# Adjacency residual block: the transposed pieces are added onto K by the load itself, issued by GpSimd

### What is the reference?

```python
Ws = 0.5 * (W + jnp.swapaxes(W, -1, -2))
A = jax.nn.sigmoid(U @ U.T)
K = Ws * A[None, :, :]
deg = jnp.maximum(K.sum(axis=-1), EPS)
d = jax.lax.rsqrt(deg)
K = K * d[:, :, None] * d[:, None, :]
y = w_scale * jnp.einsum('bnm,bmc->bnc', K, x)
x = _layernorm(x + y, axis=-1)
```

### Which lines change?

The lower chunks are no longer loaded into buffers. GpSimd's queue issues a DMA that adds them onto the upper chunk in K (`accum_op=ALU.add`), after the upper chunk has landed. VectorE's 25 additions, the four L buffers and SyncE's waits for them are gone. GpSimd issues the 25 adding loads in the order of the chunks, and between them does the scaling of row t once it has issued the chunk that is `Z_LAG` = 2 behind the row's last one. VectorE waits for the adding load before it multiplies, and makes each degree right behind the row's last multiplication.

```diff
--- before.py
+++ after.py
@@ -28,8 +28,10 @@
 """
 
 
-
-DEGREE_LAG = (0, 1, 0, 1, 0, 1, 0, 1, 0, 1, 0, 1, 0, 1, 0, 0)
+DEGREE_LAG = (0,) * 16
+
+
+Z_LAG = 2
 
 PART_ENDS = (8, 14)
 
@@ -133,7 +135,6 @@
     def count_to(items, c):
         return sum(i <= c for i in items)
 
-    NL = 4
     NPART = 2 + NG
 
 
@@ -149,7 +150,6 @@
 
         K = sb("K", [P, T, N])
         A = sb("A", [P, a_width])
-        L = sb("L", [P, NL, MOST_BLOCKS * P])
 
         left = sb("left", [P, N], f32r)
         right = sb("right", [P, N], f32r)
@@ -221,7 +221,7 @@
         right_made_dve = sem("right_made_dve")
         bank_filled = sem("bank_filled")
         bank_emptied = sem("bank_emptied")
-        dve_added = sem("dve_added")
+        chunk_added = [sem(f"chunk_added{c}") for c in range(NCH)]
         chunk_multiplied = sem("chunk_multiplied")
         deg_summed = sem("deg_summed")
         deg_made = sem("deg_made")
@@ -256,10 +256,6 @@
                 w = P * (j1 - j0)
                 sp.dma_start(K[:, t, blocks(j0, j1)],
                              upper[flat_at[c]:flat_at[c + 1]].rearrange("(p m) -> p m", m=w)).then_inc(chunk_loaded[c], 16)
-                if c >= NL:
-                    sp.wait_ge(dve_added, c - NL + 1)
-                sp.dma_start(L[:, c % NL, 0:w],
-                             lower[flat_at[c]:flat_at[c + 1]].rearrange("(p m) -> p m", m=w)).then_inc(chunk_loaded[c], 16)
 
             sp.dma_start(UN[:, :, :], U[:, :, :]).then_inc(u_loaded, 16)
             for c in range(NCH):
@@ -294,6 +290,14 @@
             pool.memset(eps_ln[:, :], EPS_LN).then_inc(const_made, 1)
             pool.wait_ge(const_made, CONSTS)
 
+            def add_lower(c):
+
+                t, j0, j1 = CHUNKS[c]
+                pool.wait_ge(chunk_loaded[c], 16)
+                pool.dma_start(K[:, t, blocks(j0, j1)],
+                               lower[flat_at[c]:flat_at[c + 1]].rearrange("(p m) -> p m", m=P * (j1 - j0)),
+                               accum_op=ALU.add).then_inc(chunk_added[c], 16)
+
             def scale_row(t):
                 pool.wait_ge(deg_made, t + 1)
                 pool.tensor_tensor(r[:, t:t + 1], deg_c[:, t:t + 1], minus_half[:, 0:1], ALU.pow).then_inc(r_made, 1)
@@ -304,7 +308,13 @@
                     pool.wait_ge(x_loaded[1], 16)
                 pool.tensor_tensor(Z[:, t, :], X[:, t, :], r[:, t:t + 1].broadcast_to([P, C]), ALU.mult).then_inc(z_made, 1)
 
-            for t in range(T):
+            done = 0
+            for c in range(NCH):
+                add_lower(c)
+                while done < T and last_chunk[done] + Z_LAG <= c:
+                    scale_row(done)
+                    done += 1
+            for t in range(done, T):
                 scale_row(t)
             pool.wait_ge(ws_loaded, 16)
             pool.tensor_tensor(s_out[:, :], r[:, :], ws.broadcast_to([P, T]), ALU.mult).then_inc(s_made, 1)
@@ -396,12 +406,6 @@
             dve.wait_ge(bank_filled, QUARTER_FILLS[0] + 1)
             dve.tensor_copy(right[0:UR, 0:Q], bank(QUARTER_FILLS[0])[UR:2 * UR, :]).then_inc(right_made_dve, 1)
 
-            def add(c):
-                t, j0, j1 = CHUNKS[c]
-                own = K[:, t, blocks(j0, j1)]
-                dve.wait_ge(chunk_loaded[c], 32)
-                dve.tensor_tensor(own, own, L[:, c % NL, 0:P * (j1 - j0)], ALU.add).then_inc(dve_added, 1)
-
             def row_sum(c):
                 t = CHUNKS[c][0]
                 n = sum(u == t for u, _, _ in CHUNKS[:c])
@@ -413,7 +417,7 @@
                 own = K[:, t, blocks(j0, j1)]
                 at = a_at(t) + P * (j0 - t)
                 dve.wait_ge(bank_emptied, fills_before_mult(c))
-                dve.wait_ge(dve_added, c + 1)
+                dve.wait_ge(chunk_added[c], 16)
                 dve.tensor_tensor_reduce(out=own, in0=own, in1=A[:, at:at + P * (j1 - j0)], scale=1.0, scalar=0.0,
                                          op0=ALU.mult, op1=ALU.add,
                                          accum_out=row_sum(c)).then_inc(chunk_multiplied, 1)
@@ -426,17 +430,12 @@
                 dve.wait_ge(deg_summed, t + 1)
                 dve.tensor_scalar(deg_c[:, t:t + 1], deg[:, t:t + 1], 2.0 * EPS_DEG, None, ALU.max).then_inc(deg_made, 1)
 
-
-            degree_at = [2 * last_chunk[t] + 2 + DEGREE_LAG[t] for t in range(T)]
+            degree_at = [last_chunk[t] + DEGREE_LAG[t] for t in range(T)]
             done = 0
             dve.wait_ge(const_made, CONSTS)
             for c in range(NCH):
-                add(c)
-                while done < T and degree_at[done] <= 2 * c + 1:
-                    degree(done)
-                    done += 1
                 multiply(c)
-                while done < T and degree_at[done] <= 2 * c + 2:
+                while done < T and degree_at[done] <= c:
                     degree(done)
                     done += 1
             for t in range(done, T):
```

### Where does the old version spend its time?

One profiled execution on the slowest core, in us unless ns is written; L12 is line 12 of the kernel. 1 busy time (PEld: TensorE's weight loads), 2 busy tenths in 40 slices (PEclk: granted clock), 3 DMA queues, 4 the chain that ended last, 5 costly groups with the idle time before them and its releaser, 6 DMA issues.

```text
span 90.6 us, 1401 instructions; the slowest of 8 cores (85.5 to 90.6 us)
## 1 busy us (share of the span) xinstructions
PE 69.9 (77%) x376; PEld 39.4 (44%) x376; DVE 61.5 (68%) x158; ACT 52.9 (58%) x191; POOL 30.2 (33%) x47
## 2 busy tenths in 40 slices
PE   0099669639999999989899995499999999981000
PEld 0064557314954547545574544134755433440000
DVE  4664635958985359799998939964498610499980
ACT  6549879930799597995968668100754482021131
POOL 6600000460193000326154305926359560003550
PEclk9999999995799999999999999859999999999855
DMA  1998899999999999999999999996010000000023
GB/s 44 135 278 220 235 311 326 310 340 338 325 309 322 322 334 336 341 328 289 281 274 290 321 268 329 360 362 218 10 33 0 7 0 0 0 0 4 9 107 116
DMA packets 8215, 19.09 MB, mean 211 GB/s; under 512 B 1040, under 2 KB 2320, under 8 KB 8208
## 3 DMA queue, kind: packets, MB, share of 16 engines
q1 hardware_dynamic: 8208, 19.01, 67.8%
HBM read 18.48 MB, written 0.52 MB: 210 GB/s over the span
## 4 chain that ended last, share of the span: by engine, by line
PE 39%; DMA 20%; DVE 14%; ACT 12%; POOL 6%; SPq 4%; issue 3%; DVEq 0%; POOLq 0%
PE Y L539 27%; DMA L<-lower 20%; PE BANKS L531 7%; ACT K L350 7%; PE BANKS L525 4%; ACT A L347 4%; POOL r L299 3%; DVE stats L459 2%; POOL Z L305 2%; DVE K L403 2%; SPq L257 2%; DVE A L452 2%; DVE sq_sum L467 2%; DVE A L450 2%; DVE K L417 1%
## 5 line engine op out<-in xcount | busy, mean ns | idle before, releaser
L539 PE MATMUL Y<-K,Z 128*64 128x512 f32 (+2 forms) x192 | 33.2, 488 | 3.4 <-POOL Z L305 3.4
L350 ACT ACTIVATE K<-BANKS 128x256 f32<-128x256 f32 (+1 forms) x64 | 23.0, 398 | 17.4 <-PE BANKS L531 17.4
L299 POOL TENSOR_TENSOR r<-deg_c,minus_half 128x1 f32<-128x1 f32 x16 | 14.8, 926 | 45.8 <-DVE deg_c L427 45.8
L403 DVE TENSOR_TENSOR K<-K,L 128x640 f32<-128x640 f32 (+7 forms) x25 | 22.4, 894 | 11.2 <-DMA L<-lower 11.1
L417 DVE CUSTOM_DVE_ANT_0 K<-K,A 128x640 f32<-128x640 f32 (+7 forms) x25 | 22.2, 886 | 3.7 <-ACT A L347 1.2
L539 PEld LDWEIGHTS Y<-K,Z 128*64 128x64 f32 x192 | 13.1, 145 | 21.9 <-issue 16.7
L531 PE MATMUL BANKS<-ident,K 128*128 128x128 f32 x120 | 19.0, 293 | 3.0 <-ACT K L350 1.4
L347 ACT ACTIVATE A<-BANKS 128x512 f32<-128x512 f32 (+3 forms) x40 | 18.7, 572 | 3.7 <-PE BANKS L525 3.7
L531 PEld LDWEIGHTS BANKS<-ident,K 128*128 128x128 f32 x120 | 13.7, 146 | 8.5 <-ACT K L350 3.5
L525 PE MATMUL BANKS<-right,left 128*128 128x512 f32 (+3 forms) x40 | 15.5, 496 | 0.8 <-issue 0.7
L350 ACT ACTIVATION_READ_ACCUMULATOR K<-BANKS 128x1 f32 x64 | 14.9, 235 | 0.0
(11 more groups left out here) (37 smaller groups left out, 30.3 us busy)
## 6 DMA issues: line engine op xcount, KB each, us to landing
K<-upper SPq DMA_DIRECT2D x6, 384.0 KB, 9.6
L<-lower SPq DMA_DIRECT2D x6, 384.0 KB, 10.7
K<-upper SPq DMA_DIRECT2D x7, 320.0 KB, 6.0
L<-lower SPq DMA_DIRECT2D x7, 320.0 KB, 6.3
K<-upper SPq DMA_DIRECT2D x5, 448.0 KB, 11.5
L<-lower SPq DMA_DIRECT2D x5, 448.0 KB, 11.6
K<-upper SPq DMA_DIRECT2D x2, 512.0 KB, 9.6
L<-lower SPq DMA_DIRECT2D x2, 512.0 KB, 9.9
```

The source lines that it names most:

```text
L299: pool.tensor_tensor(r[:, t:t + 1], deg_c[:, t:t + 1], minus_half[:, 0:1], ALU.pow).then_inc(r_made, 1)
L350: act.activation(K[:, j, blocks(a, b)], bank(i)[:, blocks(0, b - a)], ACT.Copy, accum_out=deg_parts[:, j, 2 + g:3 + g]).then_inc(bank_empt ...
L403: dve.tensor_tensor(own, own, L[:, c % NL, 0:P * (j1 - j0)], ALU.add).then_inc(dve_added, 1)
L539: last = pe.matmul(Y[C * h:C * (h + 1), k, 0:n1 - n0, :], Z[:, t, :], columns[:, h, n0:n1, :], start=(t == 0), stop=(t == T - 1))
```

### What were the times without the change?

| | |
|---|---|
| time, median of 3 runs | 92.62 us (92.38 to 93.8) |
| the profiled execution: its own time | 92.41 us |
| the profiled execution: span of the slowest core | 90.6 us (the cores: 85.5 to 90.6) |
| PE busy | 69.9 us (77%) |
| VectorE busy | 61.5 us (68%) |
| ScalarE busy | 52.9 us (58%) |
| GpSimd busy | 30.2 us (33%) |
| DMA packets of SyncE's queue | 19.01 MB, 67.8% of 16 engines' span |
| read from HBM | 18.48 MB |

### Faster or slower?

New time over old: 1.168, so slower.

| | before | after |
|---|---|---|
| time, median | 93.21 us (4 runs, 92.38 to 94.04) | 109.09 us (4 runs, 107.39 to 110.18) |
| ratio, with its 95% interval | | 1.168 (1.137 to 1.199) |
| span of the profiled execution | 90.6 us | 105.3 us |
| VectorE busy | 61.5 us | 40.9 us |
| GpSimd busy | 30.2 us | 44.5 us |

The change makes the kernel 17% slower.

A forecast was written before the change was run, and what follows sets the result against it. Bound by saturated DMA engines until about 60 us; with adding loads at twice the engine time the stream ends near 87 us, plus 0.93 + 0.57, 6 and 13.0 us: span 106, time 108 us, between 94 and 128.

The forecast's parts named there:

- The prediction's sum: Whole kernel: stream ends near 87 us, then 0.93 + 0.57, 6 and 13.0 us; span 106 us, time 108 us.
- bound by its DMA engines: Loads until about 60 us: 16 DMA engines always busy at 312 to 331 GB/s; the change gives them the addition.
- a factor of two: Lower chunks' loads: adding takes twice a plain load's engine time, 55.4 us against 27.7 us for the upper side.
- the end of the stream: Loads: 27.7 us upper side, 55.4 us lower, 2 us for U and x, 2 us to start; near 87 us.
- a second cost: GpSimd waits for a row's degree before the next load, two or three in flight; unsized, in the range's upper half.
- these 22.4 us: VectorE's additions before the change: mostly hidden behind the loads, with little of the 22.4 us on the path.
- loads that add for free: Adding loads: second read overlaps the first, stream ends near 62 us, about 89 us in all; faster by over 2% 0.12.
- The 13.0 us from the first turn of Y to the end: Kernel's ending: 13.0 us, measured in the kernel before from 77.57 us to 90.6 us and added to the forecast.
- The 6 us ahead of it: Between stream and ending: last multiplication and degree, r and Z, TensorE's remaining strips and products; 6 us together by estimate.

### Why was the prediction right?

**The main cause.** Two new costs of about the same size, less a small gain, make the 15.5 us between 92.5 and 108.0 us. The kernel before without VectorE's additions took 88.5 us, 4.0 us less. With GpSimd issuing the lower chunks in the change's order, but as plain loads that add nothing, it took 98.8 us: the new order costs 10.3 us. With the add in these loads it takes 108.0 us: the add costs 9.2 us. The shares hold for this sequence of steps; with GpSimd allowed further ahead in the later rows, the add cost 6.3 us. So even adding loads that cost no more than plain ones would have left the kernel slower than before. The prediction's sum had only the add as a new term; its direction and its time came out, the time partly by luck.

**The bound.** The prediction said that the kernel before is bound by its DMA engines for its first 60 us and that the change puts the addition on just these. The measurements bear it out: the loads' packets took 61.4 us of the 16 engines before and 80.7 us after, the last lower chunk landed at 86.6 us instead of 67.4 us, and the time rose from 93.2 to 109.1 us (ratio 1.168, 1.137 to 1.199).

**The add: an adding load takes 1.87 times the DMA engines' time of a plain one.** It took 5.64 us per MB where the plain loads beside it took 3.01. With the add alone taken out of the same 25 loads of the same queue, their packets took 27.0 us instead of 50.2 us, and the kernel took 98.8 us instead of 108.0 us. The prediction assumed a factor of two, so 55.4 us for the lower side against 50.2 us measured, and 27.7 us for the upper side; the queue of the uppers, with everything else that SyncE moves, took 30.4 us.

**The sum, and its luck.** The sum put the end of the stream at 87 us; it came at 86.6 us. It assumed engines that never run idle. The kernel that comes nearest to that, with GpSimd allowed further ahead from the sixth row of blocks on and a larger memory for its DMA descriptors, had its last lower chunk at about 79 us and took 103.2 us. So by engine time alone the stream ends some 8 us before the sum's 87 us; the sum had 5 us too many for the adding loads, and packets of the two queues overlap. In the changed kernel 6.5 us of idle time of the engines after 55 us, which the sum didn't hold, filled the gap. That is luck.

**The rounds through GpSimd.** The prediction named as a second cost that GpSimd waits for a row's degree ahead of the next load, and put it into the upper half of the range rather than the sum. It is real: the kernel just named, with GpSimd further ahead, took 4.8 us less than the changed one, and the larger descriptor memory alone gave only 1.0 us of them. With plain loads the same freedom gained only 1.9 us, so more than half of this cost goes with the add.

**VectorE's additions.** The prediction said that little of these 22.4 us is on the path. The kernel before without them took 88.5 us, 4.0 us less than with them. The sum had nothing for this gain, and nothing for the next point, which is larger.

**What the prediction missed: the new order costs time even without an add.** Its forecast for loads that add for free was about 89 us, with the early chunks coming sooner. The kernel with plain loads from GpSimd took 98.8 us, 10.3 us more than the 88.5 us of the kernel before without its additions, though both move the same bytes and do no additions; the DMA packets took 60.1 us in it, so engine time isn't the reason. Allowed further ahead, it took 96.9 us. The early chunks came later, not sooner: TensorE makes its first transpose at 15.83 us, where the kernel before has 9.78 us, since a lower chunk can start only after its upper one has landed and then runs beside all the uppers that SyncE issued without a hold. TensorE waits 9.7 us longer in all than in the kernel without additions, 6.2 us of it ahead of this first transpose. The rest lies in later rows, and from 55 to 65 us the DMA engines are only 0.48 busy there. With adding loads the late start alone costs nothing more: with the first row of blocks loaded and added the old way TensorE started at 10.45 us, and the kernel still took 109.1 us, as the adding loads still set the pace. How the 10.3 us divide between the late start, the rounds and the order of the later uppers wasn't isolated.

**The ending.** The 13.0 us from the first turn of Y to the end were taken over unchanged from the kernel before, and measured 13.05 us. The 6 us ahead of it, an estimate, measured 5.7 us (86.6 to 92.25 us).

### What carries over to other kernels?

Ask which resource is full in the stage before work is moved to it: an addition that is nearly free on VectorE (4 us of 22.4 on the path) cost 20.6 us of packet time (80.7 us against 60.1 us with plain loads) on DMA engines that had none to spare. Ask also what the new order costs when the moved work itself is left out; here that was 10.3 us, more than the 9.2 us of the add. A load that adds onto another load's result makes a chain, load, add, use, and the first chunk comes late when many other loads are already running; holding those back may help, which was not run here. And an engine that both issues loads and waits for results of earlier ones sets the number of loads in flight: look for idle DMA engines in its late, short rounds.

### What did the runs show of the hardware?

- GpSimd's queue moves plain chunks as fast as SyncE's: 3.03 us of packet time per MB in the kernel with plain loads, against 3.01 on SyncE's queue in the changed kernel. It does so in fewer packets, 2,032 for 25 plain loads against 3,600 for 25 adding ones. The figure for a queue also depends on what runs beside it: SyncE's loads took 3.23 us per MB in the kernel before.
- With only adding loads running, the engines of one core moved 137 GB/s at 0.84 busy (65 to 75 us, the changed kernel) and 178 GB/s at 0.96 busy (the same stretch with GpSimd further ahead), against 331 and 312 GB/s at full with plain loads before.
- GpSimd is busy 0.60 us with issuing a plain load and 0.90 us with an adding one (medians over all 25; the shortest took 0.53 and 0.86 us).
- With a descriptor scratch of 1024 only three adding loads were out at once at the start: the fourth was issued at 16.66 us, 0.25 us after the first had landed; with 8192 it went out at 12.24 us. The time changed by 1 us. Plain loads, which need fewer packets, were not held so: with 1024 the fourth went out at 12.39 us, before the first had landed at 14.69 us.
- The Trainium skill, "DMA: Bandwidth & Descriptors", section "SWDGE vs HWDGE vs iDMA", ties the accumulating load to GpSimd's path. No run here tried it from another engine; by that rule the add can't be had without GpSimd's part in the rounds.
